# The last shared group of the first feed-forward layer behind its barrier, and the second feed-forward layer's norms and logits in the last steps of the second attention

### What is the reference?

```python
x = x + tanh(g_xattn[0]) * L0_xattn(layernorm(x), ctx)        # 16 heads of 8
# first feed-forward layer: 32 experts, 4 of them a row, capacity 128, and a shared part
scores = sigmoid(n @ gate_w.T)                                # n = layernorm(x)
topk_idx, topk_w = route_tokens(scores, bias_corr)
routed = gather(relu2(xe @ up_w.T) @ down_w.T) * topk_w       # xe: each expert's rows of n
shared = relu2(n @ shared_up_w.T) @ shared_down_w.T           # relu2(x) = max(x, 0) ** 2
x = x + tanh(g_ffn[0]) * (routed.sum(...) + shared)
x = x + tanh(g_xattn[1]) * L1_xattn(layernorm(x), ctx, ctx)   # 8 heads of 16
# second feed-forward layer: 8 experts, 2 of them a row, and a shared part
probs = softmax(n @ gate_w.T)                                 # n = layernorm(x)
w, selected = top_k(probs, 2)
shared = (silu(n @ shared_gate.T) * (n @ shared_up.T)) @ shared_down.T
x = x + tanh(g_ffn[1]) * (shared + weighted sum of the two experts' outputs)
```

### What was edited?

In the first feed-forward layer, hidden chunks 12 to 15 and `down` of the last group leave the place ahead of the expert loop. TensorE and ScalarE report themselves done at the barrier, then do this work, and only then wait for the barrier; VectorE adds the result to X in step -3 of the second attention. The holes (constant rows of QS, written by DMA) of n = 0 and 1 are issued by ScalarE in that place and no longer by SyncE within its loop of result stores; SyncE no longer waits for them. The four table parts stand together ahead of `down` of group 2. In the first attention's last steps the transposes and column copies come earlier and by pairs of batches, the copies on VectorE, and marking begins with 8 batches. Buffers are moved so that these lifetimes fit (GA and rt), and G.relu and G.xs waits in the expert loop count three groups.

In the second, statistics, norms, transposes, column copies and gate logits of groups 0 to 2 are spread over steps NB - 2 to NB + 2 of the second attention, the logits as rows (2 matmuls of 512 columns a group, then transposes of 8 rows) where they were 8 matmuls of 8 columns a group. The first `shared_hidden` stands in step NB + 2, and the barrier behind the second attention is gone. The same moves for ScalarE's and GpSimd's parts are left out of the diff.

```diff
-        if x < 2:
-            for got in holes(e, M, d, x):
-                got.then_inc(G.late, 16)
     w.wait_ge(G.ed, PLACES)
     for n in range(2, U):
         for got in holes(e, M, d, n):
             got.then_inc(G.late, 16)
-    w.wait_ge(G.late, 16 * (PLACES - EARLY + 2 * U))
...
+    def transposed(*pairs):
+
+        for h in pairs:
+            w.wait_ge(M["w_f0"], M["n_f0"])
+            w.wait_ge(A.max, A.H * NB)
+            if h < 7:
+                w.wait_ge(G.xt, h)
+            else:
+                w.wait_ge(G.lc, 3)
+            for i in range(2):
+                n = 2 * h + i
+                w.wait_ge(G.xn, n + 1)
+                for a in range(2):
+                    got = e.transpose(BK[max(h - 6, 0)][:, 256 * a + 128 * i:256 * a + 128 * i + 128],
+                                      M["XN"][:, n, 128 * a:128 * a + 128], M["ident"][:, :])
+            got.then_inc(G.tp, 1)
 
     def logit_rows(g):
-        w.wait_ge(A.exp, A.NP * NB)
         w.wait_ge(G.xt, 2 * g + 2)
         w.wait_ge(G.lc, g)
+        if g == 3:
+            w.wait_ge(A.exp, A.NP * NB)
         for a in range(2):
-            got = e.matmul(BK[5][0:E0, :], M["GW"][:, a, :], XT[:, a, 512 * g:512 * g + 512], start=(a == 0), stop=(a == 1))
+            got = e.matmul(BK[5 if g == 3 else 1][0:E0, :], M["GW"][:, a, :], XT[:, a, 512 * g:512 * g + 512],
+                           start=(a == 0), stop=(a == 1))
         got.then_inc(G.lr, 1)
 
     def logits(g):
+        w.wait_ge(A.exp, A.NP * NB)
         w.wait_ge(G.lc, g + 1)
         for b in range(GB):
             n = GB * g + b
         got.then_inc(G.lg, 1)
 
     def at(t, k):
+        if t == NB - 1 and k in (2, 5, 9, 13):
+            transposed((2, 5, 9, 13).index(k))
         if t == NB:
-            if k == 4:
-                transposed(0)
-            if k == 5:
+            if k == 12:
                 logit_rows(0)
-                transposed(1)
-            if k == 13:
+            if k == 15:
+                logit_rows(1)
                 logits(0)
-                logit_rows(1)
-                transposed(2)
+                transposed(4)
         if t == NB + 1:
             if k == 1:
                 logits(1)
+                transposed(5)
+            if k == 15:
                 logit_rows(2)
-            if k == 2:
                 hidden(e, w, G, M, 0, 1)
-                logits(2)
-            if k == 15:
-                hidden(e, w, G, M, 2, 3)
         if t == NB + 2 and k == 15:
-            transposed(3)
+            transposed(6, 7)
             logit_rows(3)
-            hidden(e, w, G, M, 4)
+            logits(2)
             logits(3)
+            hidden(e, w, G, M, 2)
...
+def down(e, w, G, M, g):
+
+    w.wait_ge(G.sq, 4 * g + 4)
+    for b in range(GB):
+        n = GB * g + b
+        w.wait_ge(G.xs, n - 1)
+        for c in range(4):
+            got = e.matmul(M["BK"][5 + n % 2][:, 0:256], M["RLs"][(4 * g + c) % 6][:, 128 * b:128 * b + 128], M["SD"][:, c, :],
+                           start=(c == 0), stop=(c == 3))
+        got.then_inc(G.dn, 1)
+
+
+def ffn0_pe_later(e, w, G, M):
+
+    w.wait_ge(G.er, E0)
+    hidden(e, w, G, M, 12, 13, 14, 15)
+    w.wait_ge(G.ey, E0)
+    down(e, w, G, M, 3)
+    w.wait_ge(G.xs, NB)
+    w.wait_ge(G.late, 16 * (PLACES - EARLY + 2 * U))
...
-    hidden(e, w, G, M, 5)
-    down(0, 0, 1, 2, 3)
-    hidden(e, w, G, M, 6)
+    hidden(e, w, G, M, 3, 4, 5)
+    down(e, w, G, M, 0)
     places()
-    hidden(e, w, G, M, 7, 8, 9)
-    down(1, 0, 1, 2, 3)
+    hidden(e, w, G, M, 6, 7, 8, 9)
+    down(e, w, G, M, 1)
     hidden(e, w, G, M, 10, 11)
-    table(0)
-    table(1)
-    down(2, 0, 1)
-    table(2)
-    down(2, 2)
-    table(3)
-    down(2, 3)
-    hidden(e, w, G, M, 12, 13, 14, 15)
-    down(3, 0, 1, 2, 3)
+    for q in range(4):
+        table(q)
+    down(e, w, G, M, 2)
...
+def ffn0_act_later(e, w, G, M, d):
+    relu_squared(e, w, G, M, 12, 13, 14, 15)
+
+    for n in range(2):
+        for got in holes(e, M, d, n):
+            got.then_inc(G.late, 16)
+    copied_out(e, w, G, M, 3)
...
+            if k == 4:
+                columns(0)
             if k == 6:
+                columns(1)
                 normed_rows(2)
-        if t == NB + 1 and k == 5:
-            rows(12, 15)
+            if k == 10:
+                columns(2)
+            if k == 14:
+                columns(3)
+        if t == NB and k == 14:
+            logit_rows(0)
+        if t == NB + 1:
+            if k == 0:
+                logit_rows(1)
+                columns(4, 5)
+            if k == 15:
+                rows(12, 15)
+                marks(1)
         if t == NB + 2 and k == 15:
-            early = marks_dve(e, w, G, M, step, 0, 12)
-            for _ in range(3):
-                next(early)
             statistics(3, rows(15, 16))
-            next(early)
+            marks(1)
             normed_rows(3)
-            for _ in early:
+            for _ in first:
                 pass
-            for _ in marks_dve(e, w, G, M, step, 12, 16):
+            for _ in marks_dve(e, w, G, M, step, 8, 16):
                 pass
...
+def shared_added(e, w, G, M, g):
+    w.wait_ge(G.xs, GB * g + GB)
+    x, y = (M[m][:, GB * g:GB * g + GB, :].rearrange("p b t -> p (b t)") for m in ("X", "XN"))
+    e.tensor_tensor(x, x, y, ALU.add).then_inc(G.xa, 1)
+
+
+def ffn0_dve_later(e, w, G, M):
+    def at(t, k):
+        if t == -3 and k == 6:
+            shared_added(e, w, G, M, 3)
 
     return at
...
+def ffn1_pe_meanwhile(e, w, G, A, M):
+
+    BK, XT = M["BK"], M["XT1"]
+
+    def transposed(*pairs):
+
+        for h in pairs:
+            w.wait_ge(A.max, A.H * NB)
+            if h < 7:
+                w.wait_ge(G.xt, h)
+            else:
+                w.wait_ge(G.lc, 3)
+            for i in range(2):
+                n = 2 * h + i
+                w.wait_ge(G.xn, n + 1)
+                for a in range(2):
+                    got = e.transpose(BK[max(h - 6, 0)][:, 256 * a + 128 * i:256 * a + 128 * i + 128],
+                                      M["XN1"][:, n, 128 * a:128 * a + 128], M["ident"][:, :])
+            got.then_inc(G.tp, 1)
+
+    def logit_rows(g):
+        w.wait_ge(G.xt, 2 * g + 2)
+        w.wait_ge(G.lc, g)
+        w.wait_ge(A.exp, A.NP * NB)
+        for a in range(2):
+            got = e.matmul(BK[5 if g == 3 else 1][0:E1, :], M["GW1"][:, a, :], XT[:, a, 512 * g:512 * g + 512],
+                           start=(a == 0), stop=(a == 1))
+        got.then_inc(G.lr, 1)
+
+    def logits(*groups):
+        for g in groups:
+            w.wait_ge(G.lc, g + 1)
+            for b in range(GB):
+                n = GB * g + b
+                got = e.transpose(BK[2][:, E1 * n:E1 * n + E1], M["LR"][g % 2][0:E1, 128 * b:128 * b + 128],
+                                  M["ident"][0:E1, 0:E1])
+            got.then_inc(G.lg, 1)
+
+    def at(t, k):
+        if t == NB - 1 and k in (1, 3, 5, 7):
+            transposed(k // 2)
+        if t == NB:
+            if k == 3:
+                logit_rows(0)
+            if k == 7:
+                logit_rows(1)
+                logits(0)
+                transposed(4)
+        if t == NB + 1:
+            if k == 1:
+                logits(1)
+                transposed(5)
+            if k == 7:
+                logit_rows(2)
+        if t == NB + 2 and k == 1:
+            w.wait_ge(M["w_f1"], M["n_f1"])
+            shared_hidden(e, w, G, M, 0, 0)
+            transposed(6, 7)
+            logits(2)
+            logit_rows(3)
+            logits(3)
+
+    return at
+
+
+def shared_hidden(e, w, G, M, g, k):
+    XT = M["XT1"]
+    lo, size = SHARED[k]
+    n = len(SHARED) * g + k
+    gate, up = shared_banks(M, n)
+    w.wait_ge(G.xt, 2 * g + 2)
+    w.wait_ge(G.hu, n - 1)
+    for a in range(2):
+        got = e.matmul(gate[0:size, :], M["SG"][:, a, lo:lo + size], XT[:, a, 512 * g:512 * g + 512],
+                       start=(a == 0), stop=(a == 1))
+    got.then_inc(G.gate, 1)
+    for a in range(2):
+        got = e.matmul(up[0:size, :], M["SP"][:, a, lo:lo + size], XT[:, a, 512 * g:512 * g + 512],
+                       start=(a == 0), stop=(a == 1))
+    got.then_inc(G.up, 1)
+
+
 def ffn1_pe(e, w, G, M):
...
+def ffn1_act_meanwhile(e, w, G, M):
+    BK = M["BK"]
+
+    def columns(*pairs):
+        for h in pairs:
+            w.wait_ge(G.tp, h + 1)
+            e.activation(columns_of(M, h), BK[h - 6].rearrange("p (a t) -> p a t", a=2), ACT.Copy).then_inc(G.xt, 1)
+
+    def logit_rows(g):
+        w.wait_ge(G.lr, g + 1)
+        w.wait_ge(G.lg, g - 1)
+        e.activation(M["LR"][g % 2][0:E1, :], BK[5 if g == 3 else 1][0:E1, :], ACT.Copy).then_inc(G.lc, 1)
+
+    def at(t, m):
+        if t == NB + 2 and m == 1:
+            logit_rows(2)
+            columns(6, 7)
+            logit_rows(3)
+
+    return at
...
+    def columns(*pairs):
+        for h in pairs:
+            w.wait_ge(G.tp, h + 1)
```

(192 more changed lines are left out.)

### Where does the old version spend its time?

One profiled execution on the slowest core, in us unless ns is written; L12 is line 12 of the kernel. 1 busy time (PEld: TensorE's weight loads), 2 busy tenths in 40 slices (PEclk: granted clock), 3 DMA queues, 4 the chain that ended last, 5 costly groups with the idle time before them and its releaser, 6 DMA issues.

```text
span 834.8 us, 13760 instructions
## 1 busy us (share of the span) xinstructions
PE 673.9 (81%) x4766; PEld 368.0 (44%) x4767; DVE 515.4 (62%) x1276; ACT 381.4 (46%) x637; POOL 320.6 (38%) x339
## 2 busy tenths in 40 slices
PE   0589999999999799978027887789959998999980
PEld 0133333333333357667003443344438455677750
DVE  2379988888893498236258778777363722233326
ACT  1027787878777543534015645556612110343330
POOL 1643534434011100553587655651020373233440
PEclk9999999999999999989556999999965999899995
DMA  7425545565411600497366898853000122233318
GB/s 186 111 60 132 149 124 147 148 180 146 133 43 42 227 14 1 84 229 197 108 153 178 199 196 191 185 135 98 24 7 1 44 102 82 81 102 97 94 55 302
DMA packets 107182, 99.91 MB, mean 120 GB/s; under 512 B 22285, under 2 KB 93226, under 8 KB 106858
## 3 DMA queue, kind: packets, MB, share of 16 engines
q1 hardware_dynamic: 97290, 74.87, 33.0%
q0 software_dynamic: 8016, 21.54, 11.0%
q10 hardware_dynamic: 1808, 2.62, 1.1%
HBM read 46.42 MB, written 23.14 MB: 83 GB/s over the span
## 4 chain that ended last, share of the span: by engine, by line
PE 54%; DVE 11%; POOL 11%; issue 10%; DMA 7%; SPq 3%; ACT 3%; POOLq 0%; DVEq 0%; ACTq 0%
PE O L350 9%; PE S L314 9%; PE ST L1226 6%; DVE mx L461 3%; DMA ye<-QKc 3%; POOL SD L205 3%; POOL SU L205 3%; PE ST L699 2%; POOL QKc L214 2%; PE M L1243 2%; PE ST L1165 2%; PE S L1243 2%; PE M L398 2%; PE ST L322 2%; POOL QKs L223 2%
## 5 line engine op out<-in xcount | busy, mean ns | idle before, releaser
L461 DVE TENSOR_REDUCE mx<-S 128x2 f32<-128x512 f32 x384 | 250.6, 684 | 57.3 <-PE S L314 56.0
L247 ACT ACTIVATE PX<-ST 128x1024 f32<-128x1024 f32 x192 | 195.9, 1023 | 94.8 <-PE ST L322 94.1
L314 PE MATMUL S<-QS 62*128 62x256 bf16 (+1 forms) x768 | 153.5, 296 | 55.1 <-DMA QS<-QKs 34.9
L322 PE MATMUL ST<-QS 64*128 64x256 bf16 (+1 forms) x768 | 143.0, 281 | 16.4 <-DMA QS<-mxT 15.9
L350 PE MATMUL O<-PX,VA 128*32 128x256 f32 x1536 | 124.6, 398 | 0.3
L314 PEld LDWEIGHTS S<-QS 62*128 62x128 bf16 (+1 forms) x768 | 50.4, 99 | 167.8 <-DVE mx L461 88.5
L322 PEld LDWEIGHTS ST<-QS 64*128 64x128 bf16 (+1 forms) x768 | 53.8, 98 | 34.9 <-DMA QS<-mxT 19.7
L1295 POOL DMA_INDIRECT yt<-QKc,DI x39 | 37.9, 972 | 75.9 <-ACT QKc L1276 75.3
L626 POOL DMA_INDIRECT PX<-xn,TI x32 | 33.6, 1050 | 65.4 <-DVE spare L993 44.9
L186 POOL TENSOR_TENSOR X<-X,rd 128x256 f32<-128x256 f32 x16 | 11.7, 733 | 121.0 <-ACT rd L255 121.0
L1226 PE MATMUL ST<-EGU,Cb 128*128 x156 | 55.1, 477 | 0.1
(11 more groups left out here) (274 smaller groups left out, 1139.9 us busy)
## 6 DMA issues: line engine op xcount, KB each, us to landing
QS<-QKs SPq DMA_DIRECT2D x192, 128.0 KB
xe<-spare SPq DMA_DIRECT2D x13, 387.0 KB
PX<-xe SPq DMA_DIRECT2D x39, 129.0 KB, 2.0
Cb<-in_ctx SPq DMA_DIRECT2D x32, 128.0 KB, 4.0
EGU<-in_ew SPq DMA_DIRECT2D x16, 256.0 KB, 4.5
on<-OS SPq DMA_DIRECT2D x32, 128.0 KB
ye<-QKc SPq DMA_DIRECT2D x32, 128.0 KB, 4.1
QS<-yt SPq DMA_DIRECT2D x8, 512.0 KB, 7.6
```

The source lines that it names most:

```text
L247: e.activation(M["PX"][pair % 4][:, :], M["ST"][pair % 2][:, :], ACT.Exp, scale=A.scale).then_inc(A.exp, 1)
L314: got = e.matmul(M["S"][n % 2][:, 256 * a:256 * a + 256], QS[:, 0, 128 * a:128 * a + 128], QS[:, 1, :], start=True, stop=True)
L322: got = e.matmul(M["ST"][(NP * t + k // 2) % 2][:, 512 * u + 256 * a:512 * u + 256 * a + 256], QS[:, 1, 128 * a:128 * a + 128], QS[:, 0, : ...
L461: e.tensor_reduce(M["mx"][b % 2][:, :, A.row_of_max(head)], M["S"][n % 2][:, :].rearrange("p (a s) -> p a s", a=2), AX.X, ALU.max, negate= ...
```

### How fast was the old version?

| | |
|---|---|
| time, median of 3 | 838.91 us (836.59 to 839.3) |
| the profiled execution's own time | 836.62 us |
| its span in the trace | 834.8 us |
| TensorE matmul busy | 673.9 us (81%) |
| VectorE busy | 515.4 us (62%) |
| ScalarE busy | 381.4 us (46%) |
| GpSimd busy | 320.6 us (38%) |
| the chain that ended last, by engine | TensorE 54%, VectorE 11%, GpSimd 11%, issue 10%, DMA 7% |

### Faster or slower?

Run time went down by 2.5%.

The changed kernel takes 816.88 us (median of 4, 814.92 to 818.48) where the kernel before took 838.45 us (median of 4): ratio 0.9745, 95% interval 0.9712 to 0.9777, 21.6 us less. A second series gave 0.9746 (0.9715 to 0.9777). The profiled execution took 815.41 us, its span is 813.2 us.

The account below looks back on a forecast made before the run. It took TensorE's shared work ahead of the expert loop, the loop's nearby DMA limit and the work behind the second attention as bounds: 12 + 11 = 23 us, 838.9 - 23 = 816 us, range 806 to 827 us.

Parts of the forecast that it names:

- The 14 to 15 us move from a critical place into an idle one.: First layer: shared work ahead of the expert loop moves behind it, where TensorE is 0.00 us busy from 397 to 420 us.
- The loop can start at about 335 us.: First expert loop: TensorE was on shared work until 347.8 us; without it the loop starts at about 335 us.
- twelve gathers that used to run ahead of it now fall into it.: First expert loop: twelve gathers formerly ahead of the loop now run within it, a reason to count 12 us, not 15.
- The loop is near another limit ... 12 us, not 15.: First expert loop: DMA share 0.78 over 49 us and stores on the chain, so 12 us gained, not 15.
- Two holes leave the stores' queue, which helps.: First expert loop: two holes no longer stand in the result stores' queue, which helps; no size of its own.
- Nothing is gained or lost at the barrier.: Barrier before the second attention: ScalarE, with some 16 us of moved work, arrives about when needed; 0 us.
- 16 us are saved: Second layer, last attention sum to end of logits: 26.5 us falls to about 10 us with three groups done.
- I take 5 us for: Attention steps before: moved work partly paid there, VectorE and TensorE in lockstep; 5 us cost, 11 us net.
- held-up outputs: Attention's last steps: in-order norms and copies hold up the shared bank and last outputs, the reason for the 5 us.
- the 12 forecast: First layer: net gain of 12 us from the earlier expert loop.
- the 11 forecast: Second layer: net gain of 11 us, 16 saved behind the attention less 5 paid in the steps before.
- The rival to the other side: Both attentions' last steps stall 12 us each, DMA-bound loop gains nothing: 24 lost, 16 gained, about 847 us; chance slower 0.03.

Follow-up runs that it names:

- The first layer's part alone: All of the change up to the barrier, second feed-forward layer and both barriers as before, against the kernel before: 820.56 us, ratio 0.9786.
- the second layer's part alone: The kernel before with the second layer's moved norms and logits and without the second barrier, first layer untouched: 827.70 us, ratio 0.9850.

### Why the prediction came out right, and where its terms were off

I forecast 816 us and it is 816.88 us. The main cause of the gain is twofold. In the first layer the last shared group, 14 us of TensorE work ahead of the expert loop, now runs behind the loop, where TensorE stood still for 23 us; with the group put back ahead of the loop, and all else changed, the kernel took 823.43 us and its first result store came 13.6 us later. In the second layer three of four groups' norms and logits no longer stand behind the attention, and from the attention's last output to the softmax it takes 9.7 us for 28.5. The first layer's part alone gives 820.56 us where the kernel before took 839.36, the second's alone 827.70 us.

- **"The 14 to 15 us move from a critical place into an idle one."** They do. Behind the loop TensorE runs the group from 386.0 to 401.7 us, and the second attention does not start later for it.
- **"The loop can start at about 335 us."** It started at 330.1 us. The forecast left the first gather where it was, at 332.2 us; it was issued at 324.8. TensorE too was through with its own work ahead of the loop at 330.1 us and no longer at 332.3. Transposes, marking and tables all stand earlier in the changed kernel; which of them did it was not tested. This term was missing in my sum, and what it is worth at the loop's end is open: with the group back, where TensorE and not the gather decides the start, the first store is 3.3 us and the last 3.0 us earlier than before.
- **"twelve gathers that used to run ahead of it now fall into it."** Misread. Before, GpSimd issued eight, from 332.2 to 342.5 us, and then waited until 348.8 us for TensorE to begin the loop, since the program lets it run no more than eight ahead (`w.wait_ge(G.et, x - 7)`) though there are twelve buffers. In the changed kernel it has issued four when the loop begins.
- **"The loop is near another limit ... 12 us, not 15."** Right in its mechanism, but the size is less sure than it looks. From first to last result store the loop took 52.0 and 48.2 us in two profiles of the changed kernel, and 47.8 and 47.9 us in two other kernels that have this loop with the group behind it; with the group ahead of it, it took 45.0, 44.1 and 45.3 us in three kernels. So 3 to 7 us of the 14 come back. Of 16.9 us at the first store 9.9 were left at the last store in the first profile, of 17.2 us 14.0 in the second, and of 19.0 us 16.2 in the kernel with this part alone. Putting the group back costs 6.5 us by the medians and 5.0 by the ratios to the kernel before in the same series, but 6.9 and 11.0 us at the last store by the two profiles; these do not agree well. That the loss is DMA traffic is shown for a part of it: without the five reloads of weights the loop is 44.8 us and the time falls to 809.77 us. In DMA: Bandwidth & Descriptors, the section "Latency and other measured facts", the Trainium skill says that a lightly loaded memory makes a DMA's fixed cost smaller. The trace agrees: in the changed kernel the result stores issued from 345 to 355 us, at a DMA share of 1.06, took 10.1 us in the median to land, and those from 375 to 387 us, at 0.51, took 1.7 us:

```profile
345.00:355.00 10.00, 8.10 (x51) 5.73 (x49) 3.12 (x9) 4.47 (x14) 7.56 (x9) 1.00 1.06 215
375.00:387.00 12.00, 11.72 (x76) 9.55 (x74) 7.40 (x21) 5.56 (x17) 1.07 (x2) 1.00 0.51 165
```

- **"Two holes leave the stores' queue, which helps."** In the loop no help shows: with the holes moved and the group back it is 45.3 us, before it was 45.0. The help is behind it. Before, GpSimd gathered the first routed result 6.1 us after the last store was issued (5.8 us with the second layer's part alone, where the holes are as before), and its chain held 3.1 us of waiting for a hole to land:

```profile
398.49 3.11 DMA QS<-in_hole
```

  In the kernels with the holes moved, where SyncE waits for no hole, it is 4.0 to 4.3 us.
- **"Nothing is gained or lost at the barrier."** Nearly. About 2 us are gained by the holes, and ScalarE had 0.2 us to spare. From the last store to the last row-maxima DMA it takes 197.4 us in both profiles of the changed kernel, 198.8 before, and up to 201.0 in other kernels of this study, so the 2 us are no larger than what this long stretch varies by.
- **"16 us are saved" behind the attention.** It was 18.8 us from the last output to Exp (28.5 to 9.7). Before, TensorE was 20.8 us busy in that stretch, at a granted clock of 0.50, the lower of its two levels; now it is 7.0 us busy at 1.00. Before, it came to the stretch from 5.1 us without work and a tail in which it was busy 19.4 of 25.5 us; now it comes from 9.5 us in which it was busy 8.0. How much of the 18.8 us is the clock and how much the missing work was not separated. TensorE: Matmul & The Clock Gate, Part 1, in the Trainium skill gives an idle TensorE 1.2 GHz and a busy one 2.4 GHz; the trace agrees on the two levels, with a logit row of 3.51 us in one place and 1.88 in another.
- **"I take 5 us for" the steps before.** Mis-sized. From the last row-maxima DMA to the last output it took 17.2 us before, 26.9 and 25.2 us in the changed kernel's two profiles, and 27.5 us with the second layer's part alone: 8.0 to 10.3 us more, not 5. 3 to 4 of them come before the last value matmul, where VectorE's statistics, norms and copies feed TensorE's transposes in turn; 5 to 7 come after it, where three logit rows and their transposes stand ahead of the last output. The last of these rows ran at the lower clock in one profile (3.51 us) and at the full clock in the other (1.88 us). I named held-up outputs as the cost. But with the third row moved behind the last output the time was 815.06 us, no difference that can be shown, and the stretch up to the softmax was no shorter: the trace speaks for work that TensorE has to do before the last transposes in any case.

That the sum met the median within 1 us is luck in part. By the first profile the first layer gave 16.9 - 7.0 + 1.4 = 11.3 us for the 12 forecast, the second 18.8 - 9.7 = 9.1 us for the 11 forecast, and the rest of the kernel 1.2 us. By the second profile the first layer gave 17.2 - 3.2 + 1.4 = 15.4 us and the second 18.8 - 8.0 = 10.8 us. The errors of the single terms are as large as 5 us and partly cancel. The rival to the other side, 12 us lost in each attention's end, did not come: the first attention's last output is 6.3 us earlier, and the second's tail pays 8.0 to 9.7 us against 18.8 gained.

What stays open: by the medians the parts alone gave 18.8 and 11.7 us, together 30.5, the whole 21.6 and, in a second series, 21.7. The intervals are about 4, 4 and 3 us to either side, which would make some 6 us of the gap of 9 (an estimate, as if they were independent); so chance alone hardly covers it. The traces do not show where the rest would be lost: by spans the parts gave 19.0 and 6.8, together 25.8, the whole 21.6 in one profile and 25.7 in another, and in the second profile no stage's change is more than 2.1 us from the sum of the parts' changes. An interaction of the two parts is neither shown nor ruled out.

### What carries over to other kernels?

Work that is ahead of a loop on the critical engine is worth moving into that engine's next idle stretch, but read the loop's DMA share first: here 3 to 7 of the 14 us came back in a longer loop, in which TensorE then waited for gathers. Work moved from behind a pipeline into its last steps is not free there, since those steps are a chain of short waits between two engines; count the moved matmuls in full and at the clock of that place, and only what they save behind it, 18.8 us here against 8.0 to 9.7, decides. When a wait leaves an engine's program, look for its gain behind the stage as well as in it: the moved holes gave nothing in the loop and 2 us at its end. One profile of a stretch bound by DMA gives its length to within some 4 us, so such a length is to be taken from several kernels that share its code.

### What did the runs show that I had not expected?

- The same expert loop took 52.0 and 48.2 us in two executions of one kernel, and 47.8 and 47.9 us in two others with the same code there.
- Five reloads, 1.3 of 10.7 MB in that stretch (12%), cost about 7 us of the kernel's time (7.1 by the medians, 8.7 by the ratios).
- In the changed kernel's first profile TensorE had a clock of 1.00 from 576 to 602 us, busy for 22.3 of 26 us, and 0.82 over the next 9.5 us, in which it was busy for 8.0: the third logit row took 3.51 us there. In the second profile of the same kernel that row took 1.88 us. With the group back it took 1.88 us, without the reloads 3.58 us, with the second part alone 3.17 us, so the same tail can fall to either clock.
- GpSimd ran only eight gathers ahead of the loop, as the program allows: with the group back it stood still for 10.5 us after the eighth.
